# Staggering the two weighted sums of a graph network by one iteration

## What was changed

The loop is staggered. VectorE now picks the first group of iteration `it`, weighs iteration `it-1`, picks the second, makes the weighted one-hots of `it-1`, picks the third, makes the window hits of `it`, and picks the fourth; `wd` has two slots for that. TensorE's order follows: the look-up of one bank pair, the fold of `it-2`, the sums of `it-1`, the look-up of the other pair. ScalarE copies results out one iteration later, and the source codes are loaded two iterations ahead instead of one. The instructions of an iteration are the same in number and shape.

```diff
-        wd = sb("wd", [P, U * SUB])
+        wd = sb("wd", [P, 2, U * SUB])
...
                 step(0, 0, 0, 0, STEPS)
-                with eng.Fori(0, (STEPS - 3) // 2) as q:
-                    step(2 * q + 1, 1, q, 1, STEPS)
-                    step(2 * q + 2, 0, q + 1, 1, STEPS)
-                step(STEPS - 2, 1, (STEPS - 3) // 2, 1, 2)
-                step(STEPS - 1, 0, (STEPS - 1) // 2, 1, 1)
+                step(1, 1, 0, 1, STEPS)
+                with eng.Fori(0, (STEPS - 5) // 2) as q:
+                    step(2 * q + 2, 0, q + 1, 2, STEPS)
+                    step(2 * q + 3, 1, q + 1, 2, STEPS)
+                step(STEPS - 3, 0, (STEPS - 3) // 2, 2, 3)
+                step(STEPS - 2, 1, (STEPS - 3) // 2, 2, 2)
+                step(STEPS - 1, 0, (STEPS - 1) // 2, 2, 1)
...
 # SyncE
+                        if left > 2:
+                            load_sources(it + 2, par)
                         if left > 1:
-                            load(it + 1, 1 - par)
+                            load_rows(it + 1, 1 - par)
...
 # ScalarE
-                        if before:
-                            stage_parts(it - 1, 1 - par)
+                        if before > 1:
+                            stage_parts(it - 2, par)
                         if left > 2:
                             one_hots(it + 2, par, k + 1)
-                        if before:
-                            stage_folded(it - 1, 1 - par)
+                        if before > 1:
+                            stage_folded(it - 2, par)
...
 # TensorE
                         if left > 1:
-                            look(it + 1, 1 - par)
-                        sums(it, par, k)
+                            look(it + 1, 1 - par, 0)
+                        if before > 1:
+                            fold_windows(it - 2, par)
                         if before:
-                            fold_windows(it - 1, 1 - par)
+                            sums(it - 1, 1 - par, k - 1 + par)
+                        if left > 1:
+                            look(it + 1, 1 - par, 1)
...
 # VectorE: pick(it, par, u) waits for done(it - 2) of s_w instead of done(it - 1)
+                        pick(it, par, 0)
+                        if before:
+                            weigh(it - 1, 1 - par)
+                        pick(it, par, 1)
+                        if before:
+                            hot_of(it - 1, 1 - par)
+                        pick(it, par, 2)
                         window_hits(it)
-                        for u in range(U):
-                            pick(it, u)
-                        weigh(it)
-                        hot_of(it, par)
+                        pick(it, par, 3)
                     two_by_two(dve, step)
+                    weigh(STEPS - 1, 0)
+                    hot_of(STEPS - 1, 0)
```

More of the change, by code:

```diff
@@ L1217, in sum_kept_round @@
             PAIRS = U // 2
+            assert U == 4
             SUMS = 2 * U * SUB
@@ L1239, in _, with load_sources @@
                 def _(sp):
-                    def load(it, par):
+                    def load_sources(it, par):
                         for q in range(PAIRS):
@@ L1246, in load, with load_rows @@
                                              .broadcast_to([HP, GE])).then_inc(s_win[par][q], 16)
+                    def load_rows(it, par):
                         for u in range(U):
@@ L1253, in step @@
                     def step(it, par, k, before, left):
+                        if left > 2:
+                            load_sources(it + 2, par)
                         if left > 1:
-                            load(it + 1, 1 - par)
-                    load(0, 0)
+                            load_rows(it + 1, 1 - par)
+                    load_sources(0, 0)
+                    load_rows(0, 0)
+                    load_sources(1, 1)
                     if x_again:
@@ L1302, in _ @@
                     two_by_two(act, step)
-                    stage_parts(STEPS - 1, 0)
-                    stage_folded(STEPS - 1, 0)
+                    for it, par in ((STEPS - 2, 1), (STEPS - 1, 0)):
+                        stage_parts(it, par)
+                        stage_folded(it, par)
                 @block.tensor
@@ L1310, in _, with look @@
                     pe.sem_inc(s_fold, CREDIT)
[L1312 to L1326, removed]
+                    def look(it, par, q):
+                        n = it * PAIRS + q
+                        pe.wait_ge(s_oh, done(n))
+                        pe.wait_ge(s_pick, done(it * U + 2 * q + 1 - U))
+                        v = hotp[:, par * PAIRS + q, :].rearrange("n (j p) -> n j p", j=SUB)
+                        for j in range(SUB):
+                            for k in range(3):
+                                for h in range(2):
+                                    mm = nc.tensor.matmul(looked[2 * q + h][:, j * HT:(j + 1) * HT],
+                                                          v[h * HP:(h + 1) * HP, j, :],
+                                                          dinv_h3[h * HP:(h + 1) * HP, k, :],
+                                                          start=(k == 0), stop=(k == 2))
+                                    if j == SUB - 1 and k == 2:
+                                        mm.then_inc(s_look, 1)
                     def sums(it, par, k):
@@ L1348, in step @@
                         if left > 1:
-                            look(it + 1, 1 - par)
-                        sums(it, par, k)
+                            look(it + 1, 1 - par, 0)
+                        if before > 1:
+                            fold_windows(it - 2, par)
                         if before:
-                            fold_windows(it - 1, 1 - par)
-                    look(0, 0)
+                            sums(it - 1, 1 - par, k - 1 + par)
+                        if left > 1:
+                            look(it + 1, 1 - par, 1)
+                    look(0, 0, 0)
+                    look(0, 0, 1)
                     two_by_two(pe, step)
+                    fold_windows(STEPS - 2, 1)
+                    sums(STEPS - 1, 0, (STEPS - 1) // 2)
                     fold_windows(STEPS - 1, 0)
@@ L1368, in window_hits, with pick @@
                                                 ALU.is_equal).then_inc(s_hit, 1)
-                    def pick(it, u):
+                    def pick(it, par, u):
                         i = it * U + u
                         dve.wait_ge(s_look, looked_to(it * U + u // 2 * 2 + 1))
-                        dve.wait_ge(s_w, done(it - 1))
+                        dve.wait_ge(s_w, done(it - 2))
                         for j in range(SUB):
@@ L1377, in pick, with weigh @@
                                 looked[u][:, j * HT:(j + 1) * HT], ALU.is_equal, ALU.mult,
-                                accum_out=wd[:, u * SUB + j:u * SUB + j + 1])
+                                accum_out=wd[:, par, u * SUB + j:u * SUB + j + 1])
                         last.then_inc(s_pick, 1)
-                    def weigh(it):
+                    def weigh(it, par):
                         dve.wait_ge(s_pick, done(it * U + U - 1))
-                        nc.vector.tensor_tensor(wr[:, :], wd[:, :], ew[:, ds(it * NS, NS)], ALU.mult).then_inc(s_w, 1)
+                        nc.vector.tensor_tensor(wr[:, :], wd[:, par, :], ew[:, ds(it * NS, NS)], ALU.mult).then_inc(s_w, 1)
                     def hot_of(it, par):
```

## The computation

```python
def _gcn(x, W, b, row, col, ew):
    xw = x @ W
    deg = jax.ops.segment_sum(ew, col, num_segments=N) + 1.0
    dinv = jax.lax.rsqrt(deg)
    norm = dinv[row] * ew * dinv[col]
    agg = jax.ops.segment_sum(norm[:, None] * xw[row], col, num_segments=N)
    agg = agg + (dinv * dinv)[:, None] * xw
    return agg + b
out1 = _layernorm(jax.nn.gelu(_gcn(x, W1, b1, row, col, ew), approximate=False), ln1_g, ln1_b)
...
out2 = _layernorm(jax.nn.gelu(_gcn(out1, W2, b2, row, col, ew), approximate=False), ln2_g, ln2_b)
```

## Baseline

| | us |
|---|---|
| median of 3 runs | 8046.34 |
| lowest and highest run | 8027.46, 8050.54 |
| the profiled execution, its own time | 8022.03 |
| its span | 8020.3 |
| VectorE busy | 3869.4 (48%) |
| TensorE busy | 4780.3 (60%) |
| ScalarE busy | 2872.5 (36%) |
| GpSimd busy | 3644.8 (45%) |

### Profiler output for the unedited kernel

How to read it: one execution, slowest core, us unless ns; L and a number is a source line. 1 busy time by engine, 2 the same in 40 slices (tenths; PEclk the granted TensorE clock), 3 DMA queues, 4 the chain that set the end, 5 groups by cost and what they waited for, 6 DMA issues and landing times. The chain is left out here.

```text
span 8020.3 us, 163981 instructions
## 1 busy us (share of the span) xinstructions
PE 4780.3 (60%) x41016; PEld 3520.6 (44%) x41016; DVE 3869.4 (48%) x17284; ACT 2872.5 (36%) x5415; POOL 3644.8 (45%) x5091
## 2 busy tenths in 40 slices
PE   2111111111111788588788888888888587599997
PEld 1000000000000677455555555555555476478886
DVE  3222232322223888433333333333334788788886
ACT  2222222222222555332233232222223455566665
POOL 3666666666664111355555555555553111411112
PEclk6555555555555766677777787777777667699999
DMA  4555555555553677455555565565554577200000
GB/s 123 143 146 145 147 143 146 149 143 148 144 147 103 204 222 222 125 165 161 156 166 167 158 174 164 160 168 159 164 163 115 169 222 222 85 1 0 0 0 32
DMA packets 1010948, 1117.35 MB, mean 139 GB/s; under 512 B 216893, under 2 KB 749476, under 8 KB 1010441
## 3 DMA queue, kind: packets, MB, share of 16 engines
q1 hardware_dynamic: 652056, 516.07, 21.7%
q0 software_dynamic: 155136, 423.83, 20.0%
q10 hardware_dynamic: 203680, 176.57, 7.7%
HBM read 877.11 MB, written 238.87 MB: 139 GB/s over the span
## 5 line engine op out<-in xcount | busy, mean ns | idle before, releaser
L812 POOL DMA_INDIRECT counts<-tab_pr,idx x1616 | 1554.2, 962 | 1252.5 <-PE pu L1030 730.9
L812 POOL DMA_INDIRECT counts<-tab_p,idx x1616 | 1552.8, 961 | 828.6 <-issue 554.6
L1070 PE MATMUL pz<-tmpb,pieces 96*128 96x64 bf16 x1616 | 141.6, 236 | 1676.5 <-issue 815.2
L887 DVE BATCH_NORM_STATS2 st<-pz 128x6 f32<-128x64 f32 x1616 | 252.2, 219 | 1616.8 <-remote 761.6
L893 DVE TENSOR_TENSOR pieces<-counts,pz 128x256 f32<-128x256 f32 x404 | 169.1, 419 | 1552.1 <-remote 1269.1
L1030 PE MATMUL pu<-pieces,tmpb 96*128 96x512 f32 x808 | 615.5, 853 | 438.3 <-ACT pieces L1156 273.7
L1070 PEld LDWEIGHTS pz<-tmpb,pieces 96*128 96x128 bf16 x1616 | 95.1, 120 | 1750.5 <-issue 1750.5
L1040 PE MATMUL pz<-wz,pieces 96*128 96x65 f32 x3232 | 723.4, 310 | 72.8 <-ACT pieces L1159 72.4
L1414 POOL TENSOR_TENSOR acc<-acc,pieces 128x32 f32 x808 | 199.2, 247 | 1122.2 <-ACT pieces L1291 1019.4
L1041 PE MATMUL pz<-wv,pieces 128*128 128x65 f32 x3232 | 699.3, 302 | 0.0
L1471 PE MATMUL pz<-counts,pieces 128*128 128x286 bf16 x4557 | 682.7, 284 | 0.1
(11 more groups left out here) (318 smaller groups left out, 10045.3 us busy)
## 6 DMA issues: line engine op xcount, KB each, us to landing
kept_d<-counts SPq DMA_DIRECT2D x808, 256.0 KB
counts<-kept_d SPq DMA_DIRECT2D x808, 256.0 KB
pieces<-rel_d ACTq DMA_DIRECT2D x808, 192.0 KB
counts<-srcp_d SPq DMA_DIRECT2D x808, 64.0 KB
counts<-tab_p,idx POOLq DMA_INDIRECT x1616
counts<-tab_pr,idx POOLq DMA_INDIRECT x1616
tmpb<-tab_q ACTq DMA_DIRECT2D x808, 12.0 KB
tmpb<-tab_s ACTq DMA_DIRECT2D x404, 16.0 KB
```

The costliest lines, as they stand in the source:

```text
L812: pool.indirect_dma_start(out=rows[:, par, u, j, 0:width], out_offset=None, in_=table, in_offset=bass.IndirectOffsetOnAxis(ap=idx[:, 2 * h ...
L887: nc.vector.bn_stats(st16[:, u * SUB + j, :], z[:, j, 0:ED])
```

## A guess before measuring

The prediction took VectorE to set the pace, with TensorE close behind. Removing most of its 0.77 us of waits would save 0.58 us in 202 iterations, 117 us: 8046 less 117 is about 7930 us, between 7885 and 8010.

## Measured

New time over old: 1.0124, so slower.

The change made the kernel slower by about 1.2%: 8143.98 us median against 8040.97 us, a ratio of 1.0124 with a 95% interval of 1.0106 to 1.0143. That lies outside the stated range of 7885 to 8010 us, and the chance given for a slower kernel was 0.06.

A forecast was written before the change was run, and what follows sets the result against it.

The forecast's parts named there:

- VectorE sets the pace: Two stretches of 101 iterations: VectorE bounds each 5.88 us iteration, busy 5.12 us, with 0.77 us of waits to win.
- VectorE's wait for the look-up: VectorE's idle time before an iteration's first look-up: 0.29 us an iteration, most of which should go.
- three short waits: VectorE's idle time ahead of weighing, one-hots and window hits: 0.48 us an iteration, should go with picks put between.
- About 5.3 us an iteration, 117 us gained: Expected iteration after the change: 0.58 us less, 202 times, giving 117 us off 8046 us.
- The transfers can rise by about a tenth: Loads must rise from 225 GB/s by about a tenth, at a share of 0.73; taken to be possible.
- The way to a slower kernel that the prediction named: TensorE at its slower pace bounds every iteration at 6.2 us, about 8110 us; chance of slower 0.06.
- TensorE's lower level: TensorE's slow pieces: two look-ups of 1.16 us, sums 1.94, fold 1.92, 6.2 us an iteration; there TensorE sets the pace.

## Afterwards

### Why the prediction was wrong

The main cause: the pace was set not by VectorE but by a loop through the loads, which SyncE issues in program order, and the change made this loop longer. Its new order of TensorE has the fold ahead of the sums. The fold needs ScalarE's copy-out, which stands behind ScalarE's one-hots; these need source codes that SyncE issues behind the kept rows, and the kept rows wait for the sums of two iterations before, which set their buffer free. One such loop took 12.95 us for two iterations in the trace after. Exchanging fold and sums in the changed kernel, and nothing else, took the ratio from 1.0124 to 0.9909, and the same exchange the other way in the kernel before took it from 1 to 1.0219.

There is a floor besides. An iteration has four loads of kept rows and four of source codes, and SyncE needs 5.58 us to issue them even when it waits for nothing. On top comes its wait for the sums, ahead of the kept rows (waits over 400 us, divided by the iterations in them):

| order | SyncE's wait, us an iteration | 5.58 plus the wait | measured iteration, us | ratio to before |
|---|---|---|---|---|
| before | 24.2 / 67.4 = 0.36 | 5.94 | 5.93 | 1 |
| after (staggered, fold ahead of sums) | 56.5 / 61.7 = 0.92 | 6.50 | 6.49 | 1.0124 |
| before, fold put ahead of sums | 74.3 / 59.0 = 1.26 | 6.84 | 6.78 | 1.0219 |
| after, sums put ahead of fold | 0 | 5.58 | 5.59 | 0.9909 |
| after, source codes loaded one iteration earlier | 0 | 5.58 | 5.57 | 0.9903 |
| before, source codes loaded one iteration earlier | 0 | 5.58 | 5.61 | 0.9912 |

The sum comes out because SyncE has no other idle time, and by itself it doesn't say what causes what: with two loads moved to ScalarE and no stagger SyncE waits 96.9 us of 400 where VectorE sets the pace. That the wait in the first three rows is of the loop's making is shown by the edits that remove or lengthen it without touching VectorE. From before to after the iteration grew by 0.56 us, which is 113 us in 202 iterations; the kernel grew by 103 us.

- "VectorE sets the pace", so that its waits (0.77 us an iteration) are time to be won: wrong, and the step that failed. VectorE's wait for the look-up, 0.29 us of them, came from the loop through the loads: in the kernel before, still unstaggered, loading the source codes one iteration earlier alone removed it and gave 0.9912, 5.61 us an iteration. The other 0.48 us, its three short waits, could not be won while SyncE issued all loads: with 5.58 us of issuing, an iteration of 5.3 us was out of reach. And the prediction put the new order of TensorE, fold ahead of sums, at no cost; it cost SyncE 0.56 us of waiting an iteration (0.36 to 0.92). SyncE has no busy column in the table of engines, and its eight issues were not added up.
- The three short waits of VectorE, ahead of weighing, one-hots and window hits, go, and most of the wait for the first look-up with them: right for the waits named. In the trace after they are 0.0 us. But one bank pair was not refilled in time while VectorE worked on the other: in their place stand 120.0 us of 500 of waiting for the second bank pair, as its look-up comes behind the fold and the sums, and these behind the loop.
- "About 5.3 us an iteration, 117 us gained": not in this kernel. With the sums ahead of the fold and two source loads an iteration moved to ScalarE, the staggered kernel took 5.29 us an iteration and 7906.59 us against 8048.95. That it meets the 5.3 us is no proof of the sum behind them, as the loads are arranged otherwise and what holds it at 5.29 us is open. The same move without the stagger gave 5.59 us and 7960.95 us. So the stagger itself is worth 0.30 us an iteration, 54 us of the kernel by the medians, once SyncE is out of the way, and nothing that the runs can tell while SyncE's issuing is the floor (0.9909 with it, 0.9912 without).
- "The transfers can rise by about a tenth": right. They rose to 249 GB/s in that fastest kernel, from 221 in the same stretch of the kernel before. They were not the limit of the changed kernel, at 202.
- The way to a slower kernel that the prediction named was TensorE at its lower level throughout, 6.2 us an iteration and 8110 us. The time came near it by chance, for another reason: the granted clock of the stretch from 2700 to 3100 us is 0.69 before and after, and TensorE is busy for 305 of the 400 us, less than the 333 before. TensorE's lower level does lengthen single round trips of the loop; its share in the time was not separated.

That SyncE's issuing is the floor once its wait is gone, rather than something that only keeps step with another engine, was tried by itself. In the staggered kernel with the sums first, one row load cut into two, the same bytes in one issue more, made the iteration 0.50 us longer (5.59 to 6.09) and took the ratio from 0.9909 to 1.0037; two of the eight issues moved to ScalarE, the same bytes, took it to 0.9816. The Trainium skill, "DMA: Bandwidth & Descriptors", section "Issuing engines are not separate DMA queues", states that issuing from several engines saves only the sequencer's time for it, which it calls usually small, as the same DMA engines do the work. The runs agree that there is time to save in the issuing; here it was not small, as it was worth 0.0093 of the ratio. What stays open is what holds the staggered kernel at 5.29 us after that: its VectorE is busy for 368.8 of 400 us and waits 31 us for the second look-up, and no run went further.

### What to carry to other kernels

Before a wait on the busiest engine is counted as gain, go through the in-order queues that it hangs on, the one that issues the loads above all: add up its issues, for while it has them all the iteration cannot be shorter than they take (here 5.58 us against a forecast of 5.3), and then ask what its waits hang on. When a stage is moved behind another on one engine, follow each new "behind" through every engine's program order until it closes a loop, and divide the loop's time by the iterations that it spans. Here the exchange of two lines that opens the loop took 2.1% off the changed kernel, more than the change had added.

### What the runs showed of the hardware

SyncE's issue of one load showed as 0.47 us in its instruction records (median of 286 source loads), and, with the sums put ahead of the fold, its groups of four took 2.17 to 2.32 us for 256 KB loads and 2.56 us for 64 KB loads: in these kernels the time goes with the number of loads and not with their bytes. Half as many source loads with twice the bytes, each over both partition halves from two source rows, did not help: one such load showed as 0.70 us of issue, the iteration went from 5.59 to 8.56 us and the DMA share from 0.76 to 0.49. The granted clock of the stretch was 0.69 in the kernels before and after, with TensorE busy for 333 and 305 us of 400, and 0.77 with the sums put ahead of the fold, with TensorE busy for 318 us: it rose although TensorE was busy for less time than in the kernel before.
